# Four value products of a key tile together, in four column strips of TensorE

## The chip, the cores and the metric

The kernel runs on one core of a Trainium2 chip. The metric is the device time of one execution in microseconds; lower is better. The engines are TensorE (PE, with its weight loads as PEld), VectorE (DVE), ScalarE (ACT), GpSimd (POOL) and the DMA queue of SyncE (SP).

## The reference, cut to what matters

An image is a map of 128 channels by 32 x 32 places; there are 16. A first layer normalises them, takes matrix logarithms and exponentials of 2048 matrices of 32 x 32, and adds the result. The second layer treats each image as 1024 tokens of 128 channels: attention with 8 heads of 16 channels, then four small experts.

```python
def _L1_attn_ref(x, Wq, Wk, Wv, Wo, bo):
    ...
    dots = jnp.einsum('bhnd,bhmd->bhnm', q, k) * SCALE
    top_dots, top_inds = jax.lax.top_k(dots, TOPK)
    attn = jax.nn.softmax(top_dots, axis=-1)
    ...
    out = jnp.einsum('bhnk,bhnkd->bhnd', attn, vg)
    out = out.transpose(0, 2, 1, 3).reshape(b, n, h * dh)
    return out @ Wo + bo
```

TOPK is 32. The kernel's usual path weighs all 1024 keys by exp(score - maximum), and keeps a flag that says whether the 32 largest would have given another result; only then does a second, general path run. With these inputs it does not run.

## The kernel before, in words

The first half of the program (up to 4583 us of the span) is the first layer. The second half is `image_pass`, which the change touches. For each image q and k are projected, split into three bf16 parts, and stacked by 48 small DMAs per half of the heads (`stack_sp`, line 1390) so that one bf16 matmul over 96 rows gives a score in full precision.

The attention of an image is four units: two groups of four heads, times two halves of the queries (512 each). A unit takes two passes over the scores. The first pass finds each query's maximum: `score_pe` (line 1431) writes the 128 queries x 1024 keys of a head into banks 0 and 1 with two matmuls, and VectorE reads them with eight MAX8 of 128 x 128 (`phase_dve`, line 1889). The second pass uses it: `scores_t_pe` (line 1440) computes transposed scores (128 keys x 512 queries, the maximum subtracted by three more rows of q) into bank 4 or 5, ScalarE takes the exponential into a buffer `w.exp` (line 1872), and `weigh_pe` (line 1450) multiplies it by the values: 128 keys by 32 columns (16 channels and 16 columns of ones, which give the denominator), in f32, which is two passes on TensorE. Its output is a strip of 32 partitions of bank 7, `slot(j)` for head j of the group, accumulated over the eight key tiles.

A phase is 16 slots (i = 0 to 15 in `phase_pe`). In a phase the first pass of one unit and the second pass of the unit before run together. In slot i TensorE has one `score_pe`, and for x = 2i and 2i + 1 one `scores_t_pe` and one `weigh_pe` each; x counts the 32 pairs of key tile and head of a unit, kt = x // 4 and j = x % 4. The scores of slot i wait until VectorE has read those of slot i - 1 (`s.read_max`). The transposed score x waits for the exponential x - 2, which has its bank. Ahead of the scores_t of 2i + 1, `beside_pe` places other work of the image before and the image ahead: joins, averages, experts, projections, with their counterparts on ScalarE and VectorE (`beside_act`, `beside_dve`). A slot with none of it is called plain below.

At a phase's end VectorE turns the maxima into a correction (`maxima_dve`), TensorE turns it (`turn_maxima_pe`, line 1457), ScalarE copies it into q (`shift_act`, line 1465), and only then the next phase starts. `gather_act` copies bank 7 out, `denominators_pe` (line 1471) spreads the denominators, `inverse_act` inverts them (lines 1481 and 1483) and `attend_dve` (line 1488) multiplies. `join_dve` to `finish_dve` and `root_dve` are the VectorE steps of the work beside. Everything is in an order written out by hand; engines wait for each other by counting semaphores.

Phase 3 of an image ends the projections of the next image (`third_parts_dve`, line 1383), upon which SP issues the 48 DMAs for the next image's first heads; the first scores of phase 0 wait for them (`s.stack_early`).

Of the kernel before, what the change touches and what calls it, by code (L numbers as in the profile page):

```python
# [9 lines left out]
ACT = mybir.ActivationFunctionType  # L10
AX = mybir.AxisListType

P = 128
# [17 lines left out]
class Count:  # L31


    def __init__(self, sem, base=0):
        self.sem, self.base, self.n = sem, base, 0
# [15 lines left out]
def hold(eng, sem, value):  # L51

    eng.wait_ge(sem, value)
    eng.sem_inc(Passed.sem, 1)
# [982 lines left out]
QB = N // 2  # L1037
KT = N // P
# [17 lines left out]
class Tiles:  # L1056


    def __init__(self, sb):
        self.wq = sb("w_wq", [P, P])  # L1060
        self.wk = sb("w_wk", [P, P])
        self.wv = sb("w_wv", [P, P])
        self.wo = sb("w_wo", [P, GROUPS, P])
        self.bo = sb("w_bo", [P, 1])
        self.fc1t = sb("w_fc1t", [P, EXPERTS, P])
        self.lora_a = sb("w_lora_a", [P, EXPERTS, LORA])
        self.lora_out = sb("w_lora_out", [LORA, P])
        self.gates_t = sb("w_gates_t", [P, EXPERTS + 1])
        self.average = sb("w_average", [P, P])
        self.mean_column = sb("w_mean_column", [P, 1])  # L1070
        self.select = sb("w_select", [P, P])
        self.ident = sb("w_ident", [P, P], BF16)
        self.minus = sb("w_minus", [P, 2, 16])
        self.shift = sb("w_shift", [P, 16, SHIFT_ROWS], BF16)
        self.centred = sb("w_centred", [P, N])
        self.squares = sb("w_squares", [P, N])
        self.z = sb("w_z", [P, N])
        self.t = sb("w_t", [P, N])
        self.var = sb("w_var", [P, KT])
        self.var_spare = sb("w_var_spare", [P, KT])  # L1080
        self.root = sb("w_root", [P, KT])
        self.root_wide = sb("w_root_wide", [P, KT, P])
        self.parts = sb("w_parts", [P, 2, 3, N], BF16)
        self.q = sb("w_q", [P, HEADS, N], BF16)
        self.k = sb("w_k", [P, HEADS, N], BF16)
        self.v = sb("w_v", [P, KT, HEADS, SLOT])
        self.best = sb("w_best", [P, 16, OCTANTS, 8])
        self.top = sb("w_top", [P, 16])
        self.eighth = sb("w_eighth", [P, 16])
        self.widest = sb("w_widest", [P, 2, 16])  # L1090
        self.o = sb("w_o", [P, QB])
        self.inverse = sb("w_inverse", [P, QB])
        self.att = sb("w_att", [P, GROUPS, N])
        self.hid = sb("w_hid", [P, 2 * EXPERTS, QB])
        self.low = sb("w_low", [LORA, 2, QB])
        self.gate = sb("w_gate", [P, KT, EXPERTS])
        self.threshold = sb("w_threshold", [P, KT])
        self.gate_sum = sb("w_gate_sum", [P, KT])
        self.gate_wide = sb("w_gate_wide", [P, KT, LORA])

        self.scores, self.rest, self.masked, turned = (self.hid[:, 2 * n:2 * n + 2, :].rearrange("p a n -> p (a n)")
                                                       for n in range(4))
        self.turned = turned.rearrange("p (k n) -> p k n", k=KT)
        self.eight = sb("w_eight", [P, TOPK // 8, 8])
        self.minus_top = sb("w_minus_top", [P, 1])
        self.exp = [sb(f"w_exp{n}", [P, QB]) for n in range(4)]


def load_weights(nc, mem, w, dram):
# [154 lines left out]
def image_pass(nc, mem, w, s, out_dram, general):  # L1264


    banks = mem.banks
# [151 lines left out]
    def where(u):  # L1419
        return u // 2, u % 2  # L1420

    def slot(j):
        return slice(SLOT * j, SLOT * j + SLOT)

    def score_pe(u, i, base):

        g, qb = where(u)
        t, j = i // 4, i % 4
        q0 = QB * qb + P * t
        for k in range(2):  # L1430
            last = nc.tensor.matmul(banks[base + k], w.q[0:DEPTH, 4 * g + j, q0:q0 + P], w.k[0:DEPTH, 4 * g + j, half(k)],  # L1431
                                    start=True, stop=True)
        last.then_inc(s.scored, 1)

    def scores_t_pe(pe, at, u, x):
        g, qb = where(u)
        kt, j = x // 4, x % 4
        if x >= 2:
            hold(pe, s.exp_done, at * 32 + (x - 1))
        nc.tensor.matmul(banks[4 + x % 2], w.k[0:DEPTH + SHIFT_ROWS, 4 * g + j, P * kt:P * kt + P],  # L1440
                         w.q[0:DEPTH + SHIFT_ROWS, 4 * g + j, half(qb)], start=True, stop=True).then_inc(s.scores_t, 1)

    def weigh_pe(pe, at, u, x, fresh):

        g, _ = where(u)
        kt, j = x // 4, x % 4
        hold(pe, s.exp_done, at * 32 + (x + 1))
        if x == 0 and not fresh:
            hold(pe, s.den_inverse, at)
        nc.tensor.matmul(banks[7][slot(j), :], w.v[:, kt, 4 * g + j, :], w.exp[x % 4][:], start=(kt == 0),  # L1450
                         stop=(kt == KT - 1)).then_inc(s.weighed, 1)

    def turn_maxima_pe(pe, at):
        hold(pe, s.max_spread, at + 1)
# [14 lines left out]
    def denominators_pe(pe, at):  # L1469
        hold(pe, s.gathered, at + 1)  # L1470
        nc.tensor.matmul(banks[7], w.select[:], w.o[:], start=True, stop=True).then_inc(s.den_spread, 1)

    def gather_act(act, at, done, done_at, fresh):
        act.wait_ge(done, done_at)
        if not fresh:
            act.wait_ge(s.attended, at)
        nc.scalar.activation(w.o[:], banks[7], ACT.Copy).then_inc(s.gathered, 1)
# [342 lines left out]
    def phase_pe(pe, b, phase, back, front, scored=True):  # L1820
        at = b * UNITS + phase
        before = at - 1
        weighs = back or phase >= 1
        closes = back or phase >= 2
        unit = (phase - 1) % UNITS
        if phase == 0 and scored:
            hold(pe, s.stack_early, (b + 1) * STACKED)
        if phase == 1:
            hold(pe, s.v_out, b * 2 + 1)
        if phase == 2:  # L1830
            hold(pe, s.stack_late, (b + 1) * STACKED)
        if phase == 3:
            hold(pe, s.v_out, b * 2 + 2)
        for i in range(16):
            if i == 0 and scored:
                beside_pe(pe, b, phase, i, back, front)
            if i == 0 and weighs:
                hold(pe, s.shifted, at)
            if scored:
                if i >= 1:  # L1840
                    hold(pe, s.read_max, at * 16 + i)
                score_pe(phase, i, 0)
            for x in (2 * i, 2 * i + 1):
                if weighs:
                    scores_t_pe(pe, before, unit, x)
                if x == 0 and closes:
                    denominators_pe(pe, before - 1)
                if weighs and x >= 2:
                    weigh_pe(pe, before, unit, x - 2, not closes)
                if x % 2 == 0 and i >= 1 and scored:  # L1850
                    beside_pe(pe, b, phase, i, back, front)
        if weighs:
            weigh_pe(pe, before, unit, 30, not closes)
        if scored:
            if weighs:
                hold(pe, s.exp_done, before * 32 + 32)
            turn_maxima_pe(pe, at)
        if weighs:
            weigh_pe(pe, before, unit, 31, not closes)

    def phase_act(act, b, phase, back, front, scored=True):
        at = b * UNITS + phase
        before = at - 1
        weighs = back or phase >= 1
        closes = back or phase >= 2
        for i in range(16):
            for x in (2 * i, 2 * i + 1):
                if weighs:
                    act.wait_ge(s.scores_t, before * 32 + (x + 1))
                    if closes or x >= 4:  # L1870
                        act.wait_ge(s.weighed, before * 32 + (x - 3))
                    nc.scalar.activation(w.exp[x % 4][:], banks[4 + x % 2], ACT.Exp).then_inc(s.exp_done, 1)  # L1872
                if x == 0 and closes:
                    inverse_act(act, before - 1)
            if scored:
                beside_act(act, b, phase, i, back, front)
        if scored:
            shift_act(act, at, phase)
        if weighs:
            gather_act(act, before, s.weighed, before * 32 + 32, not closes)  # L1880

    def phase_dve(dve, b, phase, back, front, scored=True):
        at = b * UNITS + phase
# [28 lines left out]
    def fast_pe(pe):  # L1912
        front_pe(pe, 0, 0)
        images(pe, phase_pe)
        denominators_pe(pe, LAST)
        hold(pe, s.den_inverse, LAST + 1)
        back_pe(pe, B - 1, 2 * B - 1)
# [236 lines left out]
```

## Time and profile before

| | us |
|---|---|
| median of 3 runs | 8843.87 |
| lowest and highest | 8836.82, 8844.48 |
| span of the profiled execution | 8842.4 |
| TensorE busy | 7580.9 (86%) |
| VectorE busy | 5585.1 (63%) |
| ScalarE busy | 3724.2 (42%) |
| mean granted clock of TensorE, whole span | 0.943 |

The profile is one execution. Its own time beside its span is not listed apart; the runs' median is 1.5 us above the span. In the page's slices of 221 us a digit is the busy share in tenths. Matmuls overlap: a pass starts while the one before it drains, so the spacing of starts tells what a pass costs, and its duration is longer. In the timeline one row can be several instructions of a line in sequence (x2, x8), with the time from the first one's start to the last one's end.

### The profile page before, as it was taken

Reading aid. Unit: us, or ns where it says so; the run is one execution under the profiler, and the core shown is the slowest. Engines: PE = TensorE matmul, PEld = TensorE weight load, DVE = VectorE, ACT = ScalarE, POOL = GpSimd, SP = SyncE. Lnnn points to the kernel's source line nnn. Section 1 sums busy time; section 2 is a strip of 40 time slices with the busy share of each in tenths; the row PEclk is TensorE's granted clock in tenths of the full one; section 3 lists DMA queues with packets and bytes.
Section 4 is the critical chain, followed back from the end, with each engine's and each line's share of the span. In section 5 each row is a group of like instructions: output and inputs, shape, how many; then the busy total and the mean of one; then the engine's idle time right before and its main releaser. Section 6 shows DMA issues by size and latency. Waiting matters only on the chain. (4 is left out here: it accounts for less than half of the span.)

```text
span 8842.4 us, 603547 instructions
## 1 busy us (share of the span) xinstructions
PE 7580.9 (86%) x264045; PEld 4140.3 (47%) x264428; DVE 5585.1 (63%) x15116; ACT 3724.2 (42%) x7262; POOL 2585.4 (29%) x2412
## 2 busy tenths in 40 slices
PE   3899999999997678488739999999999999999998
PEld 2677777777776567377622222222222222222222
DVE  4789889898885457533235555555555555555553
ACT  3455555555553234144414333433333333333343
POOL 1788888888885347100000000000000000000000
PEclk9999999999998889699769999999999999999999
DMA  0000000000000000000010000000000000000000
GB/s 38 1 0 0 0 0 0 0 0 0 0 0 1 0 0 1 2 0 0 28 30 8 18 10 18 15 18 13 15 13 15 15 18 16 13 15 13 15 17 6
DMA packets 58903, 82.24 MB, mean 9 GB/s; under 512 B 26101, under 2 KB 27706, under 8 KB 58426
## 3 DMA queue, kind: packets, MB, share of 16 engines
q1 hardware_dynamic: 58426, 76.45, 3.3%
q8 instruction: 229, 3.75, 0.2%
q14 instruction: 248, 2.03, 0.1%
HBM read 17.63 MB, written 8.39 MB: 3 GB/s over the span
## 5 line engine op out<-in xcount | busy, mean ns | idle before, releaser
L1889 DVE MAX8 w_best<-psum 128x8 f32<-128x128 f32 x8192 | 1722.3, 282 | 1305.2 <-PE psum L1431 1305.1
L1872 ACT ACTIVATE w_exp<-psum 128x512 f32<-128x512 f32 x2048 | 1220.8, 597 | 2290.4 <-PE psum L1440 2288.0
L1450 PE MATMUL psum<-w_exp,w_v 128*32 128x512 f32 x4096 | 2086.3, 608 | 2.5 <-ACT w_inverse L1483 2.5
L1431 PE MATMUL psum<-w_k,w_q 96*128 96x512 bf16 x2048 | 638.8, 394 | 242.5 <-DMA w_k<-w_parts 147.7
L504 PE MATMUL psum<-e_prod_u,e_j 32*32 32x64 f32 x49152 | 771.3, 216 | 35.7 <-ACT e_prod_u L586 31.6
L1440 PE MATMUL psum<-w_q,w_k 99*128 99x512 bf16 x2048 | 797.6, 390 | 1.4 <-ACT w_q L1465 1.4
L504 PEld LDWEIGHTS psum<-e_prod_u,e_j 32*32 32x32 f32 x49152 | 709.2, 105 | 188.9 <-issue 188.9
L583 ACT ACTIVATE e_gap_sq<-e_gap 128x512 f32<-128x512 f32 x384 | 242.3, 631 | 1250.1 <-DVE e_gap L650 1250.1
L672 POOL TENSOR_TENSOR e_off<-odd,e_not_eye 128x512 f32<-128x512 f32 x384 | 643.1, 1675 | 0.0
L1431 PEld LDWEIGHTS psum<-w_k,w_q 96*128 96x128 bf16 x2048 | 124.0, 98 | 1074.9 <-issue 1074.6
L1450 PEld LDWEIGHTS psum<-w_exp,w_v 128*32 128x32 f32 x4096 | 275.7, 108 | 715.8 <-issue 715.8
L668 POOL TENSOR_TENSOR e_diag<-odd,e_eye 128x512 f32<-128x512 f32 x384 | 491.5, 1280 | 310.8 <-PE psum L477 272.5
L1440 PEld LDWEIGHTS psum<-w_q,w_k 99*128 99x128 bf16 x2048 | 204.2, 100 | 789.0 <-issue 674.0
L381 PE MATMUL psum<-e_mix,e_zs 32*32 32x32 f32 x49152 | 511.5, 196 | 67.2 <-issue 64.8
L381 PE MATMUL psum<-e_j,e_a_fixed 32*32 32x32 f32 x49152 | 495.8, 194 | 52.6 <-issue 11.3
L381 PEld LDWEIGHTS psum<-e_mix,e_zs 32*32 32x32 f32 x49152 | 479.0, 108 | 114.6 <-issue 114.5
L381 PE MATMUL psum<-e_x 32*32 32x32 f32 x49152 | 508.5, 196 | 15.5 <-issue 14.3
L381 PEld LDWEIGHTS psum<-e_j,e_a_fixed 32*32 32x32 f32 x49152 | 462.3, 104 | 95.8 <-issue 95.4
L973 PE MATMUL psum<-power 32*32 32x32 f32 x28672 | 392.4, 206 | 123.0 <-issue 102.5
L680 POOL TENSOR_TENSOR e_x_eye<-e_x,e_eye 128x512 f32<-128x512 f32 x384 | 490.5, 1277 | 0.0
L696 POOL TENSOR_TENSOR e_weighed<-odd,e_gap 128x512 f32<-128x512 f32 x384 | 489.5, 1275 | 3.5 <-DVE e_gap L650 3.5
L381 PEld LDWEIGHTS psum<-e_x 32*32 32x32 f32 x49152 | 475.8, 107 | 29.9 <-issue 16.6
(266 smaller groups left out, 10705.4 us busy)
## 6 DMA issues: line engine op xcount, KB each, us to landing
w_q<-w_parts SPq DMA_DIRECT2D x768, 32.0 KB, 2.0
w_k<-w_parts SPq DMA_DIRECT2D x768, 32.0 KB, 2.0
odd<-in_x SPq DMA_DIRECT2D x1, 8192.0 KB, 23.3
even<-in_x SPq DMA_DIRECT2D x1, 8192.0 KB, 24.6
out<-w_t SPq DMA_DIRECT2D x16, 512.0 KB, 2.6
w_hid<-in_fc SPq DMA_DIRECT2D x2, 256.0 KB
w_wo<-in_wo SPq DMA_DIRECT2D x8, 8.0 KB
w_wq<-in_wq SPq DMA_DIRECT2D x1, 64.0 KB
```

Of the source, the lines that this page charges most:

```text
L381: last = nc.tensor.matmul(bank[rows, cols], left[rows, cols], right[rows, cols], start=True, stop=True)
L504: last = nc.tensor.matmul(halves(e.pair[:, k // HALF, :])[rows, :, to], e.j[rows, cols], e.prod_u[rows, :, cols], start=True, stop=True)
L668: nc.gpsimd.tensor_tensor(as_matrices(e.diag[:]), as_matrices(e.a_at(t)), over_matrices(e.eye[:]), ALU.mult)\
L672: nc.gpsimd.tensor_tensor(as_matrices(e.off[:]), as_matrices(e.a_at(t)), over_matrices(e.not_eye[:]), ALU.mult)\
L680: nc.gpsimd.tensor_tensor(as_matrices(e.x_eye[:]), as_matrices(e.x[:]), over_matrices(e.eye[:]), ALU.add)\
L696: nc.gpsimd.tensor_tensor(e.weighed[:], e.a_at(tile_of(j, 0)), e.gap[:], ALU.mult).then_inc(weighed, 1)
L973: last = nc.tensor.matmul(banks[EXP_BANK[n]][rows, S * k:S * k + S], left[rows, k, :], right[rows, k, :], start=True, stop=True)
L1431: last = nc.tensor.matmul(banks[base + k], w.q[0:DEPTH, 4 * g + j, q0:q0 + P], w.k[0:DEPTH, 4 * g + j, half(k)], start=True, stop=True)
L1440: nc.tensor.matmul(banks[4 + x % 2], w.k[0:DEPTH + SHIFT_ROWS, 4 * g + j, P * kt:P * kt + P], w.q[0:DEPTH + SHIFT_ROWS, 4 * g + j, half(qb ...
L1450: nc.tensor.matmul(banks[7][slot(j), :], w.v[:, kt, 4 * g + j, :], w.exp[x % 4][:], start=(kt == 0), stop=(kt == KT - 1)).then_inc(s.weigh ...
L1872: nc.scalar.activation(w.exp[x % 4][:], banks[4 + x % 2], ACT.Exp).then_inc(s.exp_done, 1)
L1889: last = nc.vector.max(w.best[:, i, o, :], banks[o // 4][:, P * (o % 4):P * (o % 4) + P])
```

## The change

The products of a key tile's four heads are issued together. `weigh_pe` takes a key tile instead of an x, waits once for the tile's four exponentials, and issues four matmuls, one for each strip of 32 columns, with a semaphore update on the last alone. It is called at x = 5, 9, ..., 29, so in the even slots from 2 to 14 behind the second transposed score, for key tiles 0 to 6, and for tile 7 at the phase's end. The exponentials go round eight buffers, not four, and `s.weighed` counts 8 in a unit, not 32. Number and shape of the instructions with work in them stay.

```diff
-        self.exp = [sb(f"w_exp{n}", [P, QB]) for n in range(4)]
+        self.exp = [sb(f"w_exp{n}", [P, QB]) for n in range(2 * 4)]
...
-    def weigh_pe(pe, at, u, x, fresh):
+    def weigh_pe(pe, at, u, kt, fresh):
 
         g, _ = where(u)
-        kt, j = x // 4, x % 4
-        hold(pe, s.exp_done, at * 32 + (x + 1))
-        if x == 0 and not fresh:
+        hold(pe, s.exp_done, at * 32 + (4 * kt + 4))
+        if kt == 0 and not fresh:
             hold(pe, s.den_inverse, at)
-        nc.tensor.matmul(banks[7][slot(j), :], w.v[:, kt, 4 * g + j, :], w.exp[x % 4][:], start=(kt == 0),
-                         stop=(kt == KT - 1)).then_inc(s.weighed, 1)
+        for j in range(4):
+            last = nc.tensor.matmul(banks[7][slot(j), :], w.v[:, kt, 4 * g + j, :], w.exp[4 * (kt % 2) + j][:],
+                                    start=(kt == 0), stop=(kt == KT - 1))
+        last.then_inc(s.weighed, 1)
...
-                if weighs and x >= 2:
-                    weigh_pe(pe, before, unit, x - 2, not closes)
+                if weighs and x >= 5 and x % 4 == 1:
+                    weigh_pe(pe, before, unit, x // 4 - 1, not closes)
                 if x % 2 == 0 and i >= 1 and scored:
                     beside_pe(pe, b, phase, i, back, front)
-        if weighs:
-            weigh_pe(pe, before, unit, 30, not closes)
         if scored:
             if weighs:
                 hold(pe, s.exp_done, before * 32 + 32)
             turn_maxima_pe(pe, at)
         if weighs:
-            weigh_pe(pe, before, unit, 31, not closes)
+            weigh_pe(pe, before, unit, KT - 1, not closes)
...
-                    if closes or x >= 4:
-                        act.wait_ge(s.weighed, before * 32 + (x - 3))
-                    nc.scalar.activation(w.exp[x % 4][:], banks[4 + x % 2], ACT.Exp).then_inc(s.exp_done, 1)
+                    if closes or x >= 8:
+                        act.wait_ge(s.weighed, before * KT + (x // 4 - 1))
+                    nc.scalar.activation(w.exp[x % 8][:], banks[4 + x % 2], ACT.Exp).then_inc(s.exp_done, 1)
...
-            gather_act(act, before, s.weighed, before * 32 + 32, not closes)
+            gather_act(act, before, s.weighed, before * KT + KT, not closes)
```

TensorE's order in two plain slots in the middle of a phase. L1431 is a slot's scores, L1440 a transposed score, L1450 a product. Before:

```order
L1431 MATMUL psum<-w_k,w_q 128x512 x2
L1440 MATMUL psum<-w_q,w_k 128x512
L1450 MATMUL psum<-w_exp,w_v 32x512
L1440 MATMUL psum<-w_q,w_k 128x512
L1450 MATMUL psum<-w_exp,w_v 32x512
L1431 MATMUL psum<-w_k,w_q 128x512 x2
L1440 MATMUL psum<-w_q,w_k 128x512
L1450 MATMUL psum<-w_exp,w_v 32x512
L1440 MATMUL psum<-w_q,w_k 128x512
L1450 MATMUL psum<-w_exp,w_v 32x512
```

And now, from an even slot on:

```order
L1431 MATMUL psum<-w_k,w_q 128x512 x2
L1440 MATMUL psum<-w_q,w_k 128x512 x2
L1450 MATMUL psum<-w_exp,w_v 32x512 x4
L1431 MATMUL psum<-w_k,w_q 128x512 x2
L1440 MATMUL psum<-w_q,w_k 128x512 x2
```

The four products of two slots stand together at the end of the even slot, ahead of the odd slot's scores.

TensorE's order at the end of a phase, from the last transposed score to the next phase's first (L1457, now L1458, is the turned maxima; L1471, now L1472, the denominators of the unit before). Before:

```order
L1440 MATMUL psum<-w_q,w_k 128x512
L1450 MATMUL psum<-w_exp,w_v 32x512 x2
L1457 MATMUL psum<-w_ident,w_shift 3x128 x16
L1450 MATMUL psum<-w_exp,w_v 32x512
L1431 MATMUL psum<-w_k,w_q 128x512 x2
L1440 MATMUL psum<-w_q,w_k 128x512
L1471 MATMUL psum<-w_o,w_select 128x512
```

And now:

```order
L1440 MATMUL psum<-w_q,w_k 128x512 x2
L1458 MATMUL psum<-w_ident,w_shift 3x128 x16
L1450 MATMUL psum<-w_exp,w_v 32x512 x4
L1431 MATMUL psum<-w_k,w_q 128x512 x2
L1440 MATMUL psum<-w_q,w_k 128x512
L1472 MATMUL psum<-w_o,w_select 128x512
```

The two products (of strips 1 and 2) that stood together ahead of the turned maxima are gone from there; the last tile's four stand behind them, where one stood.

## Rows read from the trace of the kernel before

**Rows 1.** The page's busy tenths in 40 slices of the span, and TensorE's clock.

```profile
PE   3899999999997678488739999999999999999998
...
PEclk9999999999998889699769999999999999999999
```

**Rows 2.** The page's costliest groups: busy us, mean ns, idle before, releaser.

```profile
L1889 DVE MAX8 w_best<-psum 128x8 f32<-128x128 f32 x8192 | 1722.3, 282 | 1305.2 <-PE psum L1431 1305.1
...
L1450 PE MATMUL psum<-w_exp,w_v 128*32 128x512 f32 x4096 | 2086.3, 608 | 2.5 <-ACT w_inverse L1483 2.5
```

**Rows 3.** Timeline, a plain slot of phase 2: start us, us, what.

```profile
6559.40 0.60 PE L1431 MATMUL psum<-w_k,w_q 96*128 96x512 bf16 x2
...
6559.84 0.38 PE L1440 MATMUL psum<-w_q,w_k 99*128 99x512 bf16 x1
...
6560.15 1.04 PE L1450 MATMUL psum<-w_exp,w_v 128*32 128x512 f32 x2
...
6561.13 0.39 PE L1440 MATMUL psum<-w_q,w_k 99*128 99x512 bf16 x1
...
6561.45 1.05 PE L1450 MATMUL psum<-w_exp,w_v 128*32 128x512 f32 x2
...
6562.43 0.60 PE L1431 MATMUL psum<-w_k,w_q 96*128 96x512 bf16 x2
```

**Rows 4.** Timeline, slot 0 of phase 1 and the next scores.

```profile
6447.22 0.60 PE L1431 MATMUL psum<-w_k,w_q 96*128 96x512 bf16 x2
...
6447.97 1.69 DVE L1889 MAX8 w_best<-psum 128x8 f32<-128x128 f32 x8 [0.74 <-PE psum L1431]
...
6449.80 0.59 PE L1431 MATMUL psum<-w_k,w_q 96*128 96x512 bf16 x2 [0.69 <-DVE w_best L1889]
```

**Rows 5.** Timeline, image 0, phase 0, scores alone; the clock is at 0.50.

```profile
4601.08 1.01 PE L1431 MATMUL psum<-w_k,w_q 96*128 96x512 bf16 x2 [1.98 <-DVE w_best L1889]
...
4604.07 1.01 PE L1431 MATMUL psum<-w_k,w_q 96*128 96x512 bf16 x2 [1.98 <-DVE w_best L1889]
```

**Rows 6.** Timeline, first scores of phases 0, 2 and 3 and of the next phase 0.

```profile
6392.44 1.01 PE L1431 MATMUL psum<-w_k,w_q 96*128 96x512 bf16 x2 [7.95 <-DMA w_k<-w_parts]
...
6515.43 0.59 PE L1431 MATMUL psum<-w_k,w_q 96*128 96x512 bf16 x2 [0.30 <-ACT w_q L1465]
...
6589.14 0.60 PE L1431 MATMUL psum<-w_k,w_q 96*128 96x512 bf16 x2
...
6655.17 1.01 PE L1431 MATMUL psum<-w_k,w_q 96*128 96x512 bf16 x2 [7.82 <-DMA w_k<-w_parts]
```

**Rows 7.** Timeline, end of phase 3: products of strips 1 and 2 together.

```profile
6379.99 1.05 PE L1450 MATMUL psum<-w_exp,w_v 128*32 128x512 f32 x4
```

**Rows 8.** Timeline, a slot with an average beside it, and the transposed score behind.

```profile
6564.15 1.98 PE L1284 MATMUL psum<-even,w_average 128*128 x4
...
6565.98 0.38 PE L1440 MATMUL psum<-w_q,w_k 99*128 99x512 bf16 x1
```

**Rows 9.** Timeline of VectorE, phase 1: maxima of slots 8 and 10, 9 between.

```profile
6478.97 1.68 DVE L1889 MAX8 w_best<-psum 128x8 f32<-128x128 f32 x8 [1.70 <-PE psum L1431]
...
6485.59 0.50 DVE L1889 MAX8 w_best<-psum 128x8 f32<-128x128 f32 x2 [0.89 <-PE psum L1431]
```

**Rows 10.** Timeline, phase 3: the third parts, and the queue's first 24 transfers.

```profile
6356.07 1.27 DVE L1383 TENSOR_TENSOR w_parts<-w_hid,w_parts 128x512 bf16<-128x512 f32 x2
...
6357.57 15.07 SPq L1390 DMA_DIRECT2D w_q<-w_parts  x24
```

**Rows 11.** Windows: stretch, us, busy of PE, PEld, DVE, ACT, POOL, PEclk, DMA.

```profile
2857.00:3270.00 413.00, 279.25 (x19297) 246.39 (x19326) 193.89 (x300) 123.69 (x222) 149.60 (x149) 0.82 0.00 0
4346.00:4417.00 71.00, 35.33 (x1879) 32.90 (x1880) 4.80 (x18) 22.18 (x56) 0.00 (x0) 0.52 0.17 63
4583.00:4630.00 47.00, 16.17 (x32) 2.19 (x32) 26.11 (x125) 0.00 (x0) 0.00 (x0) 0.50 0.15 33
8733.00:8780.00 47.00, 43.11 (x116) 8.65 (x116) 4.63 (x12) 22.68 (x39) 0.00 (x0) 1.00 0.00 1
```

## The prediction

> **What bounds the kernel now.** I began with the page: TensorE is busy in nine tenths of nearly every slice of the second half, at a clock of 0.9 or more [rows 1]. That half is the attention, and its dearest groups are the value products, 4096 passes of line 1450 at a mean of 608 ns, and VectorE's maxima, 8192 at 282 [rows 2]. A busy engine need not be the bound, so I then read the timeline slot by slot. A slot is one i of `phase_pe`; a plain one has nothing beside it. There PE runs without a gap: from 6559.40 to 6562.43 it does the two score matmuls (0.44), a transposed score (0.31), a product (0.98), a transposed score (0.32) and a product (0.98), 3.03 in all [rows 3]. Just under that lies a second bound: the scores of slot i+1 need banks 0 and 1, which the eight maxima of slot i must have read. The first slot of a phase has no product and shows this loop alone: scores at 6447.22, maxima from 6447.97 for 1.69, next scores at 6449.80, so 2.58 [rows 4]. At half clock it is 2.99 [rows 5]. So TensorE has only 0.45 us a plain slot to give before the loop of scores and maxima takes over; in slots with a step beside them there is more. One image (images 1 to 14 are alike) takes 262.7 us: phases of 54.8, 68.2, 73.7 and 66.0, read from the first scores of each [rows 6].
>
> **What the change does to TensorE.** Four products in strips 0 to 3 of the array now stand together, after every second slot's second transposed score. Do strips run at the same time? The kernel before has the case: at the end of each phase the products of two different strips stand together, and the timeline has their four passes in 1.05 us, where one product's two passes take 1.04 to 1.05 [rows 3, 7]. So a second strip costs some 0.01. For four strips no row exists; bounds are 1.00 (as two strips) and four products in sequence, 8 passes of 0.43 and a change of form, 3.56. I take 1.00, since the row of two is the nearest.
> PE's slot then is 0.44 + 0.22 + 0.31 + 1.00 = 1.97 for even i and 0.44 + 2 x 0.22 = 0.88 for odd i (0.22 is one of the two bf16 passes in 0.44). A pair costs 2.85 instead of 6.06. PE gives up 1.6 us a slot, and the loop takes over at 2.58.
> The Trainium skill ("TensorE: Matmul & The Clock Gate", Part 3, The mechanism) says that a weight load overlaps matmuls in flight only when its row group differs. These strips all use the same rows, so by that rule the block would be 3.56; the pair in rows 7 disagrees.
>
> **The exponentials.** ScalarE's order stays. Exponential x waits for the block two key tiles back, which stands on PE ahead of transposed score x, so no new wait; that is what eight buffers buy. A block waits for exponentials that the transposed score ahead of it has waited for already. At phase ends the last block of four stands where one product stood, after `turn_maxima_pe`, +0.03, beside ScalarE's copies. The waits and semaphore updates that go are PE's sequencer's, in its shadow.
>
> **Sum at full clock, per image.**
> - Phase 0: 13 plain slots (2 to 14) from 3.03 to 2.58: gain 5.9. Slots 0 and 1 hang on the inverse of the denominators and `attend_dve`, slot 15 on `maxima_dve`, the turn and ScalarE's copies: nothing.
> - Phase 1: 68.2. Steps beside PE of four f32 passes take 1.83 (6564.15 to the next transposed score at 6565.98) [rows 8]. After: slots 0 and 1 5.6 as now; even with such a step 1.97 + 1.83 = 3.80 (2 and 10); odd 2.71 (3, 5, 7); plain 2.58 (4, 6, 11, 13); 8 and 9 stay 6.62, because `root_dve` stands between their maxima [rows 9]; 12, with gates and a hidden product, 4.7; 14 2.9; slot 15 8.9. Sum 54.9: gain 13.3.
> - Phase 2: 73.7. By the same lengths 55.0; I add 2 for the DVE steps of slots 6 and 8 to 14 that come into the open as the root does in rows 9 (there 1.5 over two bare loops). 56.9: gain 16.8.
> - Phase 3: the gain ends at `third_parts`. From then on the queue of SP issues 48 transfers; the next image's first scores wait for the last. Third parts end at 6357.3, first transfer 6357.57, scores 6392.44 [rows 6, 10]: 35.1 us that no faster TensorE shortens. The plain slots 9 to 14 gain nothing. Ahead of it 31.0 become 26.3: gain 4.7.
> Together 40.7 an image, 570 for 14. Image 0 (no experts beside it) gives 17, the last 37, and the last unit without scores 17: there 47 us have ScalarE busy for 22.7 [rows 11], and a key tile goes from 4 x 1.30 (0.32 + 0.98, as in [rows 3]) to some 3.1, four exponentials of 0.6 and 0.7 of waiting behind the block. That is 640 us.
>
> **What the clock takes back.** Here I chose most. The clock has two levels, 2.4 and 1.2 GHz. In a plain pair PE would be busy by this profile's counting for 3.06 of 5.16 us (1.04 for the scores and transposed scores of each slot with their drain, 1 for the block), 59%, where now it has no gap [rows 3]. Rows: a stretch 34% busy ran at 0.50, one of 50% at 0.52, one of 68% at 0.82 [rows 11]. A straight line gives 0.67 at 59%. I take 0.80, near the 68% row, because no piece of idleness in a pair is over 1.8 us, while the 50% stretch has long stops. At the low level an even slot is PE's, 3.6, and an odd one the loop's, 2.99: 3.3 a slot. With 0.6 of the time at the high level a plain slot is 1 / (0.6/2.58 + 0.4/3.3) = 2.82, and phase 0 gains 2.7, not 5.9. In phases 1 to 3 PE is busier, and I take a fifth to a quarter of the time at the low level at a price of 0.3 of that time (0.2 in slots of the loop, 0.5 in PE's): 4.4, 4.2 and 1.7. Cost 13.5 an image, 210 in all. 640 - 210 = 430, against the profiled execution's span of 8842.4: **8412 us**. The median of the runs shown is 8843.87, 1.5 more, which I leave aside. With the clock at 0.67 the plain slots gain next to nothing (3.0), and doubled losses leave 14 an image, 196 for 14 and some 25 for the ends: 8842 - 221 = 8621. With no loss: 8202.
> The Trainium skill (same page, A second HAM failure mode: psum-queue depth-cycling) says that short idle times between groups of matmuls are enough for the clock to swing between its levels. The 0.82 of rows 11 agrees in kind; by that rule the end at 8202 would be out.
>
> **Rivals.**
> 1. The clock stays up: 8202 to 8240. For it: each stop is short. Against: PE's share of busy time falls to 59%. Chance 0.06.
> 2. The strips pair up, or the clock costs double: a block of 1.9 adds 0.9 to PE's even slots and 0.3 to plain pairs, some 11 an image, but a fuller PE keeps its clock; 8500 to 8620, and with the low clock on top up to 8820. For it: no row shows four 128-row strips streaming at once. Chance of over 8620: 0.07.
> 3. Slower: four strips run one after another. The place is the even slot: 0.97 + 3.56 = 4.5 on PE, whose tail stands ahead of the next slot's scores, so that the loop starts 4.5 apart and then 2.58 apart. A pair is 7.1 against 6.06. It decides as soon as the block is over 2.5. Per image: phase 0 -6.5, phase 1 -2, phase 2 +2.7, phase 3 -1: 7 us slower, about 8940. Rows 7 speaks against it. Chance 0.05. It is also where the rule of the Trainium skill on row groups, cited above, leads.
> 4. No change to speak of, because the stage hangs on something else (the 35.1 us of transfers, the ends of phases): these take some 35 + 3 x 8 of 263 us an image, which is in the sum. Chance 0.02.
>
> **How the numbers follow.** The forecast with its clock anywhere between the two ends has 0.80: 8240 to 8620, from just inside the full-clock end to the end with the clock at 0.67, and that is the range. With rivals 1 to 4 (0.06, 0.07, 0.05, 0.02) it makes 1. Faster by over 0.2% (18 us, about what a measurement of this kernel tells from none): 0.80 + 0.06 + 0.07 = 0.93; same 0.02; slower 0.05.
>
> **What would show it.** Blocks of line 1450 with eight passes in 1.05 to 1.1 us; if 1.9 or 3.6, rivals 2 or 3. Plain slots in phase 0 between 2.58 and 3.3, with the scores released by w_best in both levels of clock. PE's idle time before line 1431 put down to the maxima, 0.4 us or more in every plain slot. Granted clock of the stage near 0.8 instead of 0.97. Phase 3 still ending on the transfers, 35 us after the third parts. The forecast is wrong if the clock is at or under 0.67 or over 0.95, or if slots with steps beside them do not shorten by over 1 us each.

## The result and the profile after

| | before | after |
|---|---|---|
| median, us (4 runs of each, side by side) | 8840.92 | 8466.58 |
| lowest and highest | 8836.82, 8844.48 | 8456.39, 8475.15 |
| span of the profiled execution | 8842.4 | 8469.4 |
| mean granted clock, whole span | 0.943 | 0.864 |

The ratio is 0.9576 with a 95% interval of 0.9562 to 0.9589: 374 us less. The forecast was 8412, 55 us lower, with a range of 8240 to 8620. The profiled execution itself took 8471.08, 1.7 more than its span.

The page's slices and the groups that answer to [rows 1, 2], with the scores' own:

```profile
PE   3899999999999668658864777877777777777777
...
PEclk9999999999999889769975788778778888877788
...
L1888 DVE MAX8 w_best<-psum 128x8 f32<-128x128 f32 x8192 | 1719.7, 281 | 1118.3 <-PE psum L1431 1117.2
...
L1431 PE MATMUL psum<-w_k,w_q 96*128 96x512 bf16 x2048 | 747.0, 453 | 716.2 <-DVE w_best L1888 573.4
...
L1450 PE MATMUL psum<-w_exp,w_v 128*32 128x512 f32 x4096 | 767.3, 812 | 1.1 <-ACT w_exp L1871 1.1
```

TensorE is no longer full in the second half: tenths of 7 in place of 9. What it waits for is the forecast's loop, the maxima ahead of the next scores: 573.4 us, where before 87.5 us ended on them. The 4096 passes of the products are busy for 767 us instead of 2086, though one takes longer (812 ns against 608), since several are in flight at a time. And the clock's digits fell from 9 to 7 and 8.

The timeline at the high clock answers to [rows 3, 7]. An even slot, whose scores stand at 6449.55, and the odd one behind it:

```profile
6450.51 1.07 PE L1450 MATMUL psum<-w_exp,w_v 128*32 128x512 f32 x8
6452.34 0.59 PE L1431 MATMUL psum<-w_k,w_q 96*128 96x512 bf16 x2 [0.77 <-DVE w_best L1888]
...
6454.91 0.59 PE L1431 MATMUL psum<-w_k,w_q 96*128 96x512 bf16 x2 [1.54 <-DVE w_best L1888]
```

Eight passes in four strips take 1.07 us, where four passes in two took 1.05 [rows 7]. The slot from 6452.34 to 6454.91 lasts 2.57. Now the same at the low clock, in phase 0 of the same image:

```profile
6258.20 1.01 PE L1431 MATMUL psum<-w_k,w_q 96*128 96x512 bf16 x2 [1.25 <-DVE w_best L1888]
...
6260.00 1.94 PE L1450 MATMUL psum<-w_exp,w_v 128*32 128x512 f32 x8
6261.87 1.03 PE L1431 MATMUL psum<-w_k,w_q 96*128 96x512 bf16 x2
```

The even slot is 3.67 (6258.20 to 6261.87), and the odd slot's scores at 6261.87 wait for nothing: PE is the bound there. Odd slots are 3.01 (median). The windows of the image's four phases show busy time and granted clock (columns: us, then busy us of PE, PEld, DVE, ACT and POOL, the clock, DMA):

```profile
6251.30:6307.60 56.30, 42.84 (x163) 12.00 (x164) 32.01 (x142) 21.29 (x39) 0.00 (x0) 0.67 0.03 8
6307.60:6369.70 62.10, 51.00 (x219) 20.98 (x218) 39.13 (x160) 25.00 (x47) 0.00 (x0) 0.81 0.09 20
6369.70:6426.50 56.80, 48.79 (x225) 18.52 (x224) 40.58 (x169) 25.25 (x46) 0.00 (x0) 0.90 0.03 10
6426.50:6491.20 64.70, 39.78 (x172) 12.98 (x172) 37.82 (x152) 26.13 (x48) 0.00 (x0) 0.80 0.12 26
```

The kernel before, same windows of an image:

```profile
6392.40:6447.20 54.80, 53.22 (x162) 12.91 (x163) 32.03 (x142) 22.77 (x39) 0.00 (x0) 0.96 0.02 5
...
6589.10:6655.20 66.10, 54.92 (x173) 13.71 (x173) 38.02 (x152) 27.38 (x48) 0.00 (x0) 0.96 0.11 26
```

Averaged over images 1 to 14, from first scores to first scores, with the clock granted in each:

| us / clock | phase 0 | phase 1 | phase 2 | phase 3 | image |
|---|---|---|---|---|---|
| before | 54.7 / 0.96 | 68.5 / 0.99 | 73.4 / 0.98 | 65.9 / 0.97 | 262.6 |
| after | 57.2 / 0.66 | 60.4 / 0.84 | 57.1 / 0.92 | 64.1 / 0.81 | 238.7 |
| gain | -2.5 | 8.1 | 16.4 | 1.9 | 23.9 |
| forecast | 2.7 | 8.9 | 12.6 | 3.0 | 27.2 |

Fourteen images give 334 us. Image 0 and what follows image 14 give 46, and the first layer, which the change does not touch, took 7 us longer in this execution (the stage's first scores stand at 4590.0, before at 4583.1). Together that is the 373 by which the spans differ.

### The profile page after: what moved, and what is told of

The parts are those of the page before. It is cut to its first block and busy times, and to the rows that moved or that the text cites. A ratio compares the mean times of both kernels' runs of the same rounds, so it can differ in the third digit from the quotient of the medians.

```text
span 8469.4 us, 602390 instructions
## 1 busy us (share of the span) xinstructions
PE 6627.2 (78%) x264428; PEld 4103.6 (48%) x264428; DVE 5570.2 (66%) x15116; ACT 3654.8 (43%) x7262; POOL 2582.8 (30%) x2412
## 5 line engine op out<-in xcount | busy, mean ns | idle before, releaser
L1871 ACT ACTIVATE w_exp<-psum 128x512 f32<-128x512 f32 x2048 | 1156.2, 595 | 1916.8 <-PE psum L1440 1905.1
L1431 PE MATMUL psum<-w_k,w_q 96*128 96x512 bf16 x2048 | 747.0, 453 | 716.2 <-DVE w_best L1888 573.4
L1431 PEld LDWEIGHTS psum<-w_k,w_q 96*128 96x128 bf16 x2048 | 141.9, 101 | 1543.0 <-issue 1534.5
L1440 PE MATMUL psum<-w_q,w_k 99*128 99x512 bf16 x2048 | 834.9, 451 | 28.2 <-ACT w_exp L1871 17.3
L1450 PE MATMUL psum<-w_exp,w_v 128*32 128x512 f32 x4096 | 767.3, 812 | 1.1 <-ACT w_exp L1871 1.1
L1440 PEld LDWEIGHTS psum<-w_q,w_k 99*128 99x128 bf16 x2048 | 231.0, 113 | 515.0 <-issue 404.2
L642 DVE TENSOR_TENSOR odd<-e_half,e_flipped_half 128x512 f32 (+1 forms) x384 | 469.0, 1221 | 0.1
```

What stands on the lines that cost most here:

```text
L1450: last = nc.tensor.matmul(banks[7][slot(j), :], w.v[:, kt, 4 * g + j, :], w.exp[4 * (kt % 2) + j][:], start=(kt == 0), stop=(kt == KT - 1))
L1871: nc.scalar.activation(w.exp[x % 8][:], banks[4 + x % 2], ACT.Exp).then_inc(s.exp_done, 1)
```

## The experiments

Theory A, the forecast's: four strips stream at once; what remains is the loop of scores and maxima, lengthened by a clock that falls because TensorE stands still in each pair. Theory B: the clock is a bystander, and the slots are long because a block of eight passes stands ahead of the next scores, or because of new waits on ScalarE. In each text below the numbers of this kernel before and after are 8844 (or 8841) and 8467.

**1. Keep TensorE busy without other work.** In plain slots each transposed score is computed twice, into the same place. The output stays. `stepped` is true of the slots with a step beside them.

```diff
-        nc.tensor.matmul(banks[4 + x % 2], w.k[0:DEPTH + SHIFT_ROWS, 4 * g + j, P * kt:P * kt + P],
-                         w.q[0:DEPTH + SHIFT_ROWS, 4 * g + j, half(qb)], start=True, stop=True).then_inc(s.scores_t, 1)
+        for _ in range(times):
+            last = nc.tensor.matmul(banks[4 + x % 2], w.k[0:DEPTH + SHIFT_ROWS, 4 * g + j, P * kt:P * kt + P],
+                                    w.q[0:DEPTH + SHIFT_ROWS, 4 * g + j, half(qb)], start=True, stop=True)
+        last.then_inc(s.scores_t, 1)
...
-                    scores_t_pe(pe, before, unit, x)
+                    scores_t_pe(pe, before, unit, x, 1 if stepped(phase, i, back, front) or not scored else 2)
```

> The change, with every transposed score of a plain slot computed twice into the same bank (0.22 us more each at the high clock, output unchanged). Theory A (the clock falls because TensorE is busy too little in plain slots, and the loop of scores and maxima sets them): the stage's granted clock goes from 0.81 to 0.88 or more, plain slots of phase 0 go to 2.6 to 2.8 us, phase 0 from 57 to 51 or less, the whole to 8340 to 8420. Rival B (the clock does not matter to plain slots, the block that stands ahead of the odd slot's scores does): more work on TensorE only, plain slots 0.2 to 0.4 longer, 8500 to 8560.

Measured: 8345.17, ratio to before 0.9433 (0.9417 to 0.9449), mean clock 0.900. More work made the kernel 121 us faster than the change. The total and the stage's clock (0.88) are as theory A had them. Phase 0 went from 57.2 to 52.2 at a clock of 0.88 instead of 0.66, 1.2 over the 51 expected: its plain slots are 2.57, but its slot 15 takes 11.1, longer than in the change. Its timeline:

```profile
6206.82 0.59 PE L1431 MATMUL psum<-w_k,w_q 96*128 96x512 bf16 x2 [1.12 <-DVE w_best L1895]
6207.25 1.03 PE L1441 MATMUL psum<-w_q,w_k 99*128 99x512 bf16 x4
6208.20 1.07 PE L1452 MATMUL psum<-w_exp,w_v 128*32 128x512 f32 x8
6209.39 0.59 PE L1431 MATMUL psum<-w_k,w_q 96*128 96x512 bf16 x2
```

Four passes of transposed scores stand where two were, the block is the same 1.07, and the slot is 2.57 as in the loop alone. So the block ahead of the scores is harmless at the high clock, and the clock is what made phase 0 slow. Theory B's first half falls.

**2. Two strips at the end of every slot.** The same 1.05 us of products is done twice as often, so that a pair holds twice as much product time, spread evenly.

```diff
-        for j in range(4):
+        for j in (2 * (n % 2), 2 * (n % 2) + 1):
...
-                if weighs and x >= 5 and x % 4 == 1:
-                    weigh_pe(pe, before, unit, x // 4 - 1, not closes)
+                if weighs and x >= 3 and x % 2 == 1:
+                    weigh_pe(pe, before, unit, x // 2 - 1, not closes)
```

> The change, with two products (two strips) at the end of every slot instead of four at the end of every second. Theory A: TensorE's work in a plain slot is 1.97 us in each, so it is busy more and more evenly, the clock is 0.9 or more, and plain slots come to 2.6; slots with a step beside them in odd places pay 1.1 more. Together 8380 to 8480. Rival B (the block of four is what is slow ahead of the odd scores): the same plain slots, but at an unchanged clock near 0.81. Rival C (strips share a limit, so that a second costs nothing and a third and fourth do): blocks of two take 1.05 and blocks of four clearly more; here the whole would be under 8400.

```profile
6206.72 0.59 PE L1431 MATMUL psum<-w_k,w_q 96*128 96x512 bf16 x2 [0.55 <-DVE w_best L1889]
6207.15 0.59 PE L1440 MATMUL psum<-w_q,w_k 99*128 99x512 bf16 x2
6207.67 1.05 PE L1451 MATMUL psum<-w_exp,w_v 128*32 128x512 f32 x4
6209.29 0.59 PE L1431 MATMUL psum<-w_k,w_q 96*128 96x512 bf16 x2 [0.56 <-DVE w_best L1889]
```

Measured: 8366.41 (0.9468, 0.9452 to 0.9484), 14 us under the expected bracket; clock 0.919. The total also lies under rival C's 8400, but that rival needs blocks of four that take clearly more than blocks of two, and they take 1.07 against 1.05 at the high clock, so it is out. Rival B wanted an unchanged clock and is out too. Plain slots hold 2.57 and idle 0.55 each, in place of 0.55 to 0.77 and 1.54 in turn. Phase 0 takes 51.1. Phase 2 takes 61.5 against 57.1: in slots with steps beside them TensorE is the bound, and there two blocks of 1.05 cost what one saves. Packing four strips pays where TensorE is full, and costs clock where it is not.

**3. The sequence that rival 3 spoke of.** Each product is computed four times into its own strip (the sum is scaled alike in the values and the denominators), so that a block has 32 passes.

```diff
-        for j in range(4):
+        for r in range(4):
+            for j in range(4):
...
-                                    start=(kt == 0), stop=(kt == KT - 1))
+                                    start=(kt == 0 and r == 0), stop=(kt == KT - 1 and r == 3))
```

> The change, with each product of a block issued four times over into its strip (numerator and denominator both fourfold, so the quotient is the same): eight passes one behind the other in each strip, the length that the block would have if the four strips ran in sequence, 3.56 us. Theory A: even slots 4.5, odd 2.6 to 2.9, the clock at 0.97 or more, the whole 8860 to 9000, slower than before the change. If strips running together were no part of the gain: under 8600.

```profile
6565.64 0.59 PE L1431 MATMUL psum<-w_k,w_q 96*128 96x512 bf16 x2 [1.55 <-DVE w_best L1889]
...
6566.60 3.64 PE L1451 MATMUL psum<-w_exp,w_v 128*32 128x512 f32 x32
6570.17 0.60 PE L1431 MATMUL psum<-w_k,w_q 96*128 96x512 bf16 x2
...
6572.76 0.59 PE L1431 MATMUL psum<-w_k,w_q 96*128 96x512 bf16 x2 [1.55 <-DVE w_best L1889]
```

Measured: 9338.45 (1.0563, 1.0545 to 1.058). The block is 3.64 and the pair 7.12 (6565.64 to 6572.76), as expected. The total is not: 338 to 478 us over the bracket. Phases grew against before by 14.8, 5.8, 2.5 and 7.6, where the rival had 6.5, 2, -2.7 and 1. Three things were left out. The last block stands between the turn and the next phase: slot 15 of phase 0 takes 12.5 instead of 8.3. The clock, expected at 0.97 or more, was 0.93 in the stage: slot 2 of phase 0 takes 6.17 at a clock of 0.72 in thirteen of the fourteen images, and 4.53 at 1.00 in the other. And phase 3 no longer ends on its transfers. That the three make up the whole difference was not added up. The chain that ended last, this kernel:

```profile
PE 39%; DVE 9%; issue 3%; ACT 1%; SPq 0%; DVEq 0%; ACTq 0%; DMA 0%
```

and the kernel after:

```profile
PE 24%; DVE 12%; SPq 6%; issue 4%; ACT 1%; DMA 0%; DVEq 0%; ACTq 0%
```

The queue of SP has left the chain. The row also says something of the strips: 32 passes in 3.64 are 0.11 each, a quarter of the 0.43 that a pass alone takes, so four strips go on streaming at once for as long as they are fed.

**4. The change with four buffers.**

```diff
-        self.exp = [sb(f"w_exp{n}", [P, QB]) for n in range(2 * 4)]
+        self.exp = [sb(f"w_exp{n}", [P, QB]) for n in range(4)]
...
-            last = nc.tensor.matmul(banks[7][slot(j), :], w.v[:, kt, 4 * g + j, :], w.exp[4 * (kt % 2) + j][:],
+            last = nc.tensor.matmul(banks[7][slot(j), :], w.v[:, kt, 4 * g + j, :], w.exp[j][:],
...
-                    if closes or x >= 8:
-                        act.wait_ge(s.weighed, before * KT + (x // 4 - 1))
+                    if closes or x >= 4:
+                        act.wait_ge(s.weighed, before * KT + x // 4)
```

> The change with four exponential buffers: exponential x waits for the block one key tile back, which now ends a slot later than its first transposed score. Theory A: ScalarE has the time, plain slots stay where the loop or the clock puts them, 8460 to 8520. If the eight buffers carry part of the gain: TensorE waits in slots with steps beside them, 8550 to 8700.

Measured: 8660.93 (0.9793, 0.9776 to 0.9809), 194 over the change and in the bracket of the text's second case, where the buffers carry part of the gain. ScalarE in phase 3, and the same place in the kernel after:

```profile
6513.74 1.08 ACT L1871 ACTIVATE w_exp<-psum 128x512 f32<-128x512 f32 x2 [8.64 <-PE psum L1450]
6514.71 1.09 ACT L1367 ACTIVATE w_parts<-psum 128x512 bf16<-128x512 f32 x2
```

```profile
6438.49 0.60 ACT L1871 ACTIVATE w_exp<-psum 128x512 f32<-128x512 f32 x1 [3.24 <-PE psum L1440]
6438.98 1.08 ACT L1367 ACTIVATE w_parts<-psum 128x512 bf16<-128x512 f32 x2
```

With four buffers an exponential waits for the block that reads its buffer, and that block stands behind a step on TensorE: 8.64 us of waiting here, with the first parts of line 1367 queued behind it. Over the span ScalarE's wait for the blocks is 1660 us in 448 stops. Slots 3 to 5 of phase 3 take 4.8, 6.0 and 4.8 instead of 3.1, 3.7 and 3.3 (medians of the images). The second half of theory B is thus true of four buffers, and the eight are what keeps it out of the change.

**5. The kernel before with eight buffers.** The buffer's index is x % 8 instead of x % 4, and ScalarE waits for seven products fewer in place of three.

```diff
-                    if closes or x >= 4:
-                        act.wait_ge(s.weighed, before * 32 + (x - 3))
-                    nc.scalar.activation(w.exp[x % 4][:], banks[4 + x % 2], ACT.Exp).then_inc(s.exp_done, 1)
+                    if closes or x >= 8:
+                        act.wait_ge(s.weighed, before * 32 + (x - 7))
+                    nc.scalar.activation(w.exp[x % 8][:], banks[4 + x % 2], ACT.Exp).then_inc(s.exp_done, 1)
```

> The kernel before with eight exponential buffers, products one by one as they were. Theory A (the gain is the strips running together; the buffers only allow it): TensorE has no gap in its slots, so nothing to gain, 8830 to 8850, the same within 0.2%. Theory B (more buffers are a gain of their own, as the 194 us between four and eight buffers in the changed kernel could say): 8650 to 8800.

Measured: 8841.3 against 8840.78 (1.0003, 0.9994 to 1.0012). No change: alone the buffers give nothing, with the blocks they give more than half of the gain (194 of 373).

**6. Each phase what suits it.** Two strips a slot in phases 0 and 3, where few steps stand beside, four in 1 and 2.

```diff
-        for j in range(4):
+        for j in range(n % 4, n % 4 + size):
...
+        size = 2 if phase in (0, 3) and scored else 4
...
-                if weighs and x >= 5 and x % 4 == 1:
-                    weigh_pe(pe, before, unit, x // 4 - 1, not closes)
+                if weighs and x > size and x % size == 1:
+                    weigh_pe(pe, before, unit, x - 1 - size, size, not closes)
```

> Two strips at the end of every slot in phases 0 and 3, four at the end of every second slot in phases 1 and 2. Theory A (where TensorE has little beside it, an even load keeps the clock up; where it has much, a short block is worth more): phase 0 near 51 us, phase 3 near 61.5, phases 1 and 2 as in the change, 60 and 57; 8320 to 8370, under both the change and the run with two strips throughout. If the clock has to be won back in phases 1 and 2 at once with the loss at a phase's end: 8370 to 8420.

Measured: 8318.0 (0.9412, 0.9399 to 0.9425), 2 us under the bracket. Phases: 50.2, 60.7, 56.8, 61.7, so 0 and 3 are about what two strips gave them (51.1, 61.5), and 1 and 2 about what four do.

**7. The same, with phase 1's plain slots filled** by doubled transposed scores, as in the first run.

```diff
-                    scores_t_pe(pe, before, unit, x)
+                    scores_t_pe(pe, before, unit, x, 2 if phase == 1 and not stepped(phase, i, back, front) and scored else 1)
```

> As e6, and the transposed scores of phase 1's plain slots computed twice, as in e1. Theory A: phase 1 goes from 60 to 58, the whole 20 to 40 us under e6. If the clock in phase 1 was lost at the phase's start and end alone: no change against e6, or up to 10 us more.

Measured: 8288.05 (0.9378, 0.9365 to 0.939), 30 us under the sixth. Phase 1 went from 60.7 at a clock of 0.83 to 57.7 at 0.90; the other phases grew by under 0.8. It is the fastest version here, 553 us under before. Its windows, to be held against those of the change above:

```profile
6166.70:6215.20 48.50, 38.02 (x162) 11.02 (x163) 31.98 (x142) 21.23 (x39) 0.00 (x0) 0.95 0.03 7
6215.20:6273.80 58.60, 49.03 (x231) 20.87 (x230) 39.17 (x161) 25.12 (x48) 0.00 (x0) 0.89 0.10 23
6273.80:6330.60 56.80, 48.82 (x225) 18.56 (x224) 40.57 (x169) 25.26 (x46) 0.00 (x0) 0.90 0.03 10
6330.60:6393.20 62.60, 40.22 (x173) 12.32 (x173) 37.90 (x152) 26.09 (x48) 0.00 (x0) 0.90 0.12 27
```

## Why the prediction was right, and where it was off

The sum's mechanism held: the products shrink, the loop of scores and maxima takes over, and the clock takes back part. By its steps:

- **The block of four at 1.00** measured 1.07 at the high clock, 1.94 at the low. Nearest row, right value. The Trainium skill ("TensorE: Matmul & The Clock Gate", Part 3, The mechanism) lets a weight load overlap matmuls in flight only in another row group, from which the prediction worked out 3.56 and a kernel slower than before. This trace disagrees with that rule: in the block at 6450.51 the weight loads of the four strips, all on the same rows, start 6 to 7 ns apart while the first passes, 0.62 long, are in flight, and the eight passes end after 1.07. The third experiment shows what a block of that length costs: 9338.
- **Plain slots of 2.58 high, 3.6 and 2.99 low**: measured 2.57, 3.67 and 3.01. Right. That a plain slot hangs on the maxima is in the rows above and in the 573 us.
- **"I take 0.80, near the 68% row"** for the clock of the plain slots is the step that missed most. Phase 0, nearly all plain slots, ran at 0.66. The straight line through [rows 11] had said 0.67, and I went by the shortness of the stops instead. But the line's agreement is luck too: its 59% was counted with passes at the high clock, and the rows it went through are shares as recorded, low passes at their longer durations among them. As recorded, phase 0 is 76% busy (42.84 of 56.30) at 0.67, and in the seventh run 78% (38.02 of 48.50) at 0.95: one share, two clocks. What differs in the rows is the idle time: 0.77 and 1.54 in a plain pair of the change at the high clock, 0.55 and 0.55 in one of two strips, where phase 0 ran at 0.89 to 0.92. Most pairs of the change's phase 0 were nearer the low 6.68 than the high 5.15: of 84 pairs (slots 2 to 13, images 1 to 14) 64 took over 6 us and 11 under 5.3, with a mean of 6.18, where 6.06 was before. Slots 2 to 14 together take 40.0 instead of 39.4. The text had priced that case ("the plain slots gain next to nothing (3.0)") and not chosen it.
- **Phase ends at +0.03** were missed as well. Slot 15 of phase 0 takes 10.3 instead of 8.3. The timeline of image 7 (10.16 against 8.31):

```profile
6302.46 1.54 PE L1458 MATMUL psum<-w_ident,w_shift 128*3 128x128 bf16 x13 [3.45 <-DVE w_shift L1500]
6303.70 1.07 PE L1450 MATMUL psum<-w_exp,w_v 128*32 128x512 f32 x3
6303.80 0.52 PE L1458 MATMUL psum<-w_ident,w_shift 128*3 128x128 bf16 x3
6304.12 1.67 PE L1450 MATMUL psum<-w_exp,w_v 128*32 128x512 f32 x5
```

  The turn's sixteen matmuls, 1.05 before, start at a low clock and have the block's first products among their last three. ScalarE's copies start 1.90 after them instead of 1.09, which is 0.8 of the 1.85. Another 0.4 is the maxima's later end (first reduction 2.90 after slot 15's scores instead of 2.47), and the rest, some 0.6, lies between the copies and the next scores, where the remaining products and the value projections of line 1355 stand. The fourteen images tie that part to the clock as well: from the first copy to the next scores it is 2.59 in each image before, at a clock of 1.00, and after the change 3.0 to 3.3 where the clock over the last products was 0.58 to 0.67, and 3.6 to 4.0 where it was 0.50. These 1.9 an end and 0.6 in the plain slots make phase 0 a loss of 2.5.
- **Phase 1** gained 8.1 where 8.9 was forecast, **phase 3** 1.9 instead of 3.0, at a clock of 0.84 and 0.81. The mis-sized term is "a fifth to a quarter of the time at the low level": with two levels, those clocks mean 0.32 and 0.38 of the time, and 0.15 in phase 2. The price held in phase 1: the 5.2 us by which it missed its full-clock gain of 13.3 are 0.27 of the 19.6 us at the low level, against the 0.3 put down. The loss falls on few slots. Slots 2 and 10 of phase 1 were forecast at 3.80 and take 5.95, which is longer than the 4.84 and 4.89 before; slot 2 of phase 3 went from 4.83 to 6.32. In the first run the same slots 2 and 10 take 3.74 in the images where the clock was 1.00 in them. Slot 2 of phase 1 in image 7:

```profile
6312.99 1.01 PE L1431 MATMUL psum<-w_k,w_q 96*128 96x512 bf16 x2 [1.46 <-DVE w_best L1888]
...
6314.23 3.62 PE L1518 MATMUL psum<-w_att,w_wo 128*128 128x512 f32 x4
...
6318.20 1.48 PE L1450 MATMUL psum<-w_exp,w_v 128*32 128x512 f32 x8
6319.61 0.60 PE L1431 MATMUL psum<-w_k,w_q 96*128 96x512 bf16 x2
```

  The clock was 0.54 over the slot, and the step's four passes take 3.62 where the same step took 1.98 before. The odd slots 3 and 5 shortened from 4.84 to 2.6.
- **Phase 2** gained 16.4, the full-clock figure of 16.8 nearly. The 4.2 put down to the clock did not fall due: the phase ran at 0.92, TensorE was busy for 48.79 of 56.80 us of it in image 7, and slots 4 and 8 had a clock of 1.00 in all fourteen images. An even slot with a step beside it takes 3.93, from 6387.56 to 6391.49, where 3.80 was forecast:

```profile
6387.56 0.60 PE L1431 MATMUL psum<-w_k,w_q 96*128 96x512 bf16 x2
...
6388.31 1.93 PE L1554 MATMUL psum<-w_hid,w_lora_a 128*64 128x512 f32 x4
...
6390.49 1.07 PE L1450 MATMUL psum<-w_exp,w_v 128*32 128x512 f32 x8
6391.49 0.60 PE L1431 MATMUL psum<-w_k,w_q 96*128 96x512 bf16 x2
```

- **The transfers of phase 3** held: the first starts at 6456.18 and the next scores at 6491.22 wait for the last, 35.0 us, where it was 34.9 before [rows 6, 10] (the forecast's 35.1 counts from the end of the third parts). What stands ahead of them went from 31.1 to 29.4, not to 26.3 and not to the 28.0 that the forecast's 1.7 for the clock leaves.

```profile
6491.22 1.01 PE L1431 MATMUL psum<-w_k,w_q 96*128 96x512 bf16 x2 [7.77 <-DMA w_k<-w_parts]
```

- **The ends of the stage** gave 46 where 50 was forecast (71 less 21 of the 210): image 0 gave 8 and the rest 37, where the sum had 17 and 54 before those 21. In the last unit a key tile takes 2.96 (blocks at 8401.72 and 8404.68), 3.1 forecast.

- **The signs of being wrong** were met in part, which the forecast's total does not show: phase 0's clock of 0.66 is under the 0.67 that the text named (the stage's is 0.80), and not every slot with a step beside it shortened by over 1 us: slots 4, 6 and 8 of phase 2 shortened by 0.97, 0.96 and 0.32, and slots 2 and 10 of phase 1 and slot 2 of phase 3 became longer.

The working has two small slips of 0.1: the slots listed for phase 1 add up to 54.8 and not 54.9, and 55.0 and 2 for phase 2 make 57.0. In sum the four phases were off by -5.2, -0.8, +3.8 and -1.1, and these make 3.3 an image, 46 over fourteen; with 4 at the ends and the 7 of the first layer that is the 57 between 430 and 373. The size came out well in part by luck: the loss of phase 0 was missed, and phase 2 gave back most of it. Of the rivals, 1 (8202 to 8240) is refuted by the clock. Rival 2's strips do not pair up, but its other half, a clock that costs double, is true of phase 0: it ended 8.4 under the full-clock gain of 5.9, where 3.2 was put down. Rival 3's pair was right, and its 7 us an image was over four times too small (30.7). That "eight buffers buy" no new wait was right, and their worth, 194 us, stood nowhere.

The clock's part is shown by the first and the seventh run: more passes on TensorE, nothing taken away, and 121 and 30 us less. The Trainium skill (same page, A second HAM failure mode: psum-queue depth-cycling) says that short idle times between groups of matmuls are enough for swings; the traces agree in kind: between 4640 us and the end the change spends 1483 us at the low level in 251 stretches, the kernel before 215 in 34, the seventh run 685 in 107.

Left open: whether a useful filler (steps of the experts placed in phase 0's plain slots) would win the same, since none was moved here.

## What to carry to other kernels

Matmuls with few output columns, put side by side in column strips, cost one; but count what the freed engine then does. Here the bound moved to VectorE, and TensorE's idle time cost clock though each stop of a plain pair was under 2 us. A recorded busy share is no guide to that, since it rises when the clock falls: 76% stood beside 0.67, and 78% beside 0.95. Pack tightly where TensorE has other work beside it, loosely where it has not, and give the buffers that let the packed block be late.

## What the hardware did that was not expected

- The third and fourth strip are all but free: products of two strips take 1.05 us, of four 1.07.
- The clock falls between one pair and the next: the block at 6450.51 has its eight passes in 1.07, the one at 6456.05 in 1.94. Between them TensorE stood still for 0.77 and 1.54.

```profile
6455.34 0.79 PE L1440 MATMUL psum<-w_q,w_k 99*128 99x512 bf16 x2
6456.05 1.94 PE L1450 MATMUL psum<-w_exp,w_v 128*32 128x512 f32 x8
6457.92 1.03 PE L1431 MATMUL psum<-w_k,w_q 96*128 96x512 bf16 x2
```

- Strips run beside matmuls of another form too. In the rows of the phase end, the first passes of three products of line 1450 start at 6303.70, and the last three matmuls of the turn, line 1458, start from 6303.80 on while those run: the turn uses strip 3, the products strips 0 to 2.
